# Scaling node features in fp32, rounding four tiles to fp16 at once and subtracting four tiles in one instruction

**Profile.** One profiled execution on the slowest core, in us unless ns is written; L12 is line 12 of the kernel. 1 busy time (PEld: TensorE's weight loads), 2 busy tenths in 40 slices (PEclk: granted clock), 3 DMA queues, 4 the chain that ended last, 5 costly groups with the idle time before them and its releaser, 6 DMA issues.

```text
span 71.3 us, 1055 instructions; the slowest of 8 cores (69.9 to 71.3 us)
## 1 busy us (share of the span) xinstructions
PE 44.2 (62%) x251; PEld 32.8 (46%) x254; DVE 50.4 (71%) x283; ACT 34.0 (48%) x132; POOL 4.0 (6%) x15
## 2 busy tenths in 40 slices
PE   0000709999999998399899979988889300030000
PEld 0000709899999896399334544333537200020000
DVE  0050999970999811999999999999825788947500
ACT  0600080998397590479654599300030557991000
POOL 5000430000000000020000020000000000001300
PEclk9999999999999999999999999999999965555555
DMA  0799999899999999998930000000000000000040
GB/s 0 188 171 260 257 368 245 129 165 170 147 165 175 179 165 165 156 175 156 184 74 0 5 0 0 0 0 0 0 9 0 0 0 0 0 0 9 19 134 13
DMA packets 2025, 6.92 MB, mean 97 GB/s; under 512 B 224, under 2 KB 736, under 8 KB 1760
## 3 DMA queue, kind: packets, MB, share of 16 engines
q0 software_dynamic: 288, 4.19, 36.3%
q1 hardware_dynamic: 1440, 2.23, 11.0%
q10 hardware_dynamic: 288, 0.39, 2.4%
HBM read 10.75 MB, written 0.26 MB: 154 GB/s over the span
## 4 chain that ended last, share of the span: by engine, by line
DVE 46%; PE 18%; ACT 16%; DMA 9%; issue 4%; DVEq 1%; SPq 1%; ACTq 0%
DVE sb_arena L537 11%; DVE sb_arena L548 10%; DMA sb_xs<-x 9%; PE bank L776 5%; ACT sb_arena L271 5%; DVE sb_z L388 5%; PE bank L783 5%; DVE sb_stats L384 3%; PE bank L846 2%; PE bank L851 2%; ACT L356 2%; ACT L350 2%; ACT sb_sg L353 2%; PE bank L811 1%; PE bank L805 1%
## 5 line engine op out<-in xcount | busy, mean ns | idle before, releaser
L805 PE MATMUL bank<-sb_arena 128*128 128x512 bf16 x61 | 16.1, 407 | 1.1 <-DVE sb_arena L537 0.8
L783 PEld LDWEIGHTS bank<-sb_probe,sb_zT 128*128 128x128 f32 x64 | 14.5, 333 | 0.2 <-ACT sb_zT L279 0.2
L783 PE MATMUL bank<-sb_probe,sb_zT 128*128 128x24 f32 x64 | 14.1, 375 | 0.0
L271 ACT ACTIVATE sb_arena<-sb_z 128x127 f32<-128x127 f32 x30 | 8.8, 297 | 8.7 <-DVE sb_z L388 8.7
L384 DVE BATCH_NORM_STATS2 sb_stats<-sb_xs 128x6 f32<-128x128 f32 x32 | 8.0, 284 | 6.2 <-DMA sb_xs<-x 6.2
L805 PEld LDWEIGHTS bank<-sb_arena 128*128 128x128 f16 x64 | 6.1, 106 | 8.9 <-DVE sb_arena L537 2.2
L548 DVE TENSOR_SCALAR sb_arena<-sb_raw,sb_pw 128x512 bf16<-128x512 bf16 x32 | 10.1, 350 | 0.0
L300 ACT ACTIVATE sb_arena<-sb_z,sb_gs 128x127 f16<-128x127 f32 x32 | 9.6, 386 | 0.7 <-DVE sb_gs L519 0.7
L537 DVE SCALAR_TENSOR_TENSOR sb_arena<-sb_z,sb_gs,sb_arena 128x127 f16<-128x127 f32 x32 | 9.7, 351 | 0.0
L776 PE MATMUL bank<-sb_idf,sb_z 128*128 128x128 f32 x32 | 8.6, 430 | 1.6 <-DVE sb_z L388 1.6
L388 DVE TENSOR_SCALAR sb_z<-sb_xs,sb_nmean 128x128 f32<-128x128 f32 x32 | 7.8, 282 | 0.0
(11 more groups left out here) (123 smaller groups left out, 55.2 us busy)
## 6 DMA issues: line engine op xcount, KB each, us to landing
sb_raw<-adj POOLq DMA_DIRECT2D x2, 2048.0 KB, 23.7
sb_xs<-x SPq DMA_DIRECT2D x7, 256.0 KB, 8.3
sb_w_all<-weights ACTq DMA_DIRECT2D x1, 257.0 KB, 6.3
out<-sb_res SPq DMA_DIRECT2D x2, 128.0 KB, 3.0
sb_xs<-x ACTq DMA_DIRECT2D x1, 128.0 KB, 3.1
sb_xs<-x SPq DMA_DIRECT2D x1, 128.0 KB, 3.0
```

Source lines behind the costliest of these rows:

```text
L271: last = act.activation(zsq[:, t, 1:F], z[:, t, 1:F], ACT.Square, accum_out=s[:, t:t + 1])
L783: last = pe.matmul(pProbe[t // (TILES // 2)][:, t % (TILES // 2), :], zT[:, g % 2, k * P:(k + 1) * P], probe[:, :], start=True, stop=True)
L805: return pe.matmul(pAgg[:, :], features, edges, start=start and t == 0, stop=stop and t == TILES - 1)
```

**Starting point.**

- median of 3 runs: 73.2 us (72.99 to 77.38)
- profiled execution: 73.11 us, span of its slowest core 71.3 us
- spans of the 8 cores: 69.9 to 71.3 us
- busy in the span: PE 44.2, DVE 50.4, ACT 34.0, POOL 4.0 us
- share of the chain that ended last: DVE 46%, PE 18%, ACT 16%, DMA 9%, issue 4%
- L300 (ACT, 128x127 to f16): x32, 9.6 us busy
- L537 (DVE, 128x127 to f16): x32, 9.7 us busy, 11% of the chain
- L548 (DVE, 128x512 masks): x32, 10.1 us busy, 10% of the chain

**Task.**

```python
h = relu(layernorm(x))
logx = logmap0(h)
tmp = concat([0, logx[:, 1:] @ W_gcn])
h_in = logmap0(proj(expmap0(tmp)))
h = h_in @ W_att
e = h @ a_att[:F] + (h @ a_att[F:]).T
att = softmax(where(adj > 0, e, -9e15), axis=1)
h_prime = att @ h                       # the sum over neighbours
out = x + expmap0(sigmoid(logmap0(proj(elu(h_prime)))))
```

**Modification.** There is a new fp32 buffer `full` for two chunks. ScalarE writes the scaled tiles of a chunk there (four instructions of 127 columns), waits for itself, and rounds all four tiles (508 columns) to fp16 in one instruction. VectorE subtracts the fp16 chunk from `full` in one instruction of 508 columns. `hi_ready` now counts chunks, not tiles; a chunk's buffer is written again once the subtraction of the chunk two before is done. The column operations that stood between the four remainders of a chunk now follow its one subtraction.

```diff
+        full = sb("full", [P, 2, CT, F])
@@ high(n), ScalarE
                 if n in PARTS:
                     act.wait_ge(g_ready, part(n) + 1)
-                for t in range(n * CT, (n + 1) * CT):
-                    act.activation(ghi[:, t, 1:F], z[:, t, 1:F], ACT.Copy, scale=gs[:, t:t + 1]).then_inc(hi_ready, 1)
+                if n >= 2:
+                    act.wait_ge(lo_ready, n - 1)
+                for k in range(CT):
+                    t = n * CT + k
+                    last = act.activation(full[:, n % 2, k, 1:F], z[:, t, 1:F], ACT.Copy, scale=gs[:, t:t + 1])
+                last.then_inc(full_ready, 1)
+                act.wait_ge(full_ready, n + 1)
+                act.activation(ghi[:, n * CT:(n + 1) * CT, 1:F], full[:, n % 2, :, 1:F], ACT.Copy).then_inc(hi_ready, 1)
@@ low, VectorE
-            def low(n, t):
-                if t == 0:
-                    dve.wait_ge(g_ready, part(n) + 1)
-                    dve.wait_ge(hi_ready, (n + 1) * CT)
-                t += n * CT
-                ins = dve.scalar_tensor_tensor(glo[:, t, 1:F], z[:, t, 1:F], gs[:, t:t + 1], ghi[:, t, 1:F],
-                                               ALU.mult, ALU.subtract)
-                if t % CT == CT - 1:
-                    ins.then_inc(lo_ready, 1)
+            def low(n):
+                dve.wait_ge(hi_ready, n + 1)
+                tiles = slice(n * CT, (n + 1) * CT)
+                dve.tensor_tensor(glo[:, tiles, 1:F], full[:, n % 2, :, 1:F], ghi[:, tiles, 1:F],
+                                  ALU.subtract).then_inc(lo_ready, 1)
@@ chunks 0 to 3, VectorE
                 for t in range(n * CT, (n + 1) * CT):
                     masks(t)
                     next(between, None)
-                for t in range(CT):
-                    low(n, t)
+                low(n)
+                for _ in range(CT):
                     next(between, None)
@@ chunk n, TensorE
                 for t in range(n * CT, (n + 1) * CT):
-                    pe.wait_ge(hi_ready, t + 1)
+                    pe.wait_ge(hi_ready, n + 1)
                     pe.wait_ge(masks_ready, t + 1)
                     neighbours(t, ghi[:, t, :], mask[:, t, :], True, False)
```

More of the change, by code:

```diff
@@ L165, in layer @@
         iq_ready, q_stored = sem("iq_ready"), sem("q_stored")
-        hi_ready, lo_ready, masks_ready = (sem(n) for n in ("hi_ready", "lo_ready", "masks_ready"))
+        full_ready, hi_ready, lo_ready, masks_ready = (sem(n) for n in (
+            "full_ready", "hi_ready", "lo_ready", "masks_ready"))
         bad_ready, bad_made, flag_ready = sem("bad_ready"), sem("bad_made"), sem("flag_ready")
```

**Estimate beforehand.** VectorE was taken to set the time where the change acts. Five remainders saving 0.4 us each give 2.0 us, less 0.9 lost before `gs`, so 73.2 - 1.1 = 72.1 us, range 71.2 to 73.7.

**Outcome.** Run time went down by 1.1%.

| | before | after |
|---|---|---|
| median of 16 runs | 73.98 us | 72.69 us |
| ratio of the kernel after to the one before | | 0.989 (95% interval 0.985 to 0.992) |
| profiled execution, span of its slowest core | 73.11, 71.3 us | 72.34, 70.6 us |
| spans of the 8 cores | 69.9 to 71.3 us | 68.8 to 70.6 us |

In some runs of either kernel the slowest core takes up to 10 us longer; the ratio leaves these runs out, so it is not the quotient of the two medians. Of the 73.2 us that the forecast started from, the ratio makes a gain of 0.83 us, with the interval 0.57 to 1.08 us. The forecast said 1.1 us, 1.5%. The gain is small but larger than the uncertainty of the measurement.

The account below looks back on a forecast made before the run.

Parts of the forecast that it names:

- a change of under 2%: Whole kernel: time within 2% of before, chance 0.62; faster by over 2% had 0.25, slower by over 2% 0.13.
- 0.4 us a chunk and 1.7 us: VectorE: one subtraction for four remainders saves 0.4 us a chunk; after `gs` a chunk needs 1.05 + 0.65 = 1.7 us.
- TensorE's sums start as soon as the last remainder is done: End of VectorE's masks and remainders after `gs`: TensorE's sums follow the last remainder at once; no size given.
- The last subtraction ends near 49.8 instead of 50.9: Last chunk on VectorE: `ghi` near 48.7, last masks near 49.0, last subtraction ending near 49.8 us instead of 50.9.
- five shorter remainders less the delay of `gs`: VectorE's net gain: five remainders after the turn give 5 x 0.4 = 2.0 us, less 0.9 lost before, 1.1 us.
- A loss in chunks 0 to 3, `gs` 0.9 us later: First half: ScalarE has 2.4 us more work against 1.5 us idle, so `gs` comes about 0.9 us later, near 41.2.
- Column operations in a row eat what the single subtraction saves: VectorE, chunks 0 to 3: successive column operations take 0.2 us instead of 0.1, eating the 0.4 us a chunk.
- The tail behind it: Part of the kernel behind the sums: claimed not to change.
- ScalarE 1.8 us a chunk, nearly equal to VectorE: After `gs`: ScalarE needs 1.2 + 0.6 = 1.8 us a chunk, VectorE 1.7, two nearly equal rates.
- The strongest way to the other side: Costlier whole-chunk handoffs: ScalarE 2.2 us a chunk, `gs` 2 us late, kernel 74.1 us; no chance of its own given.

**Why the prediction was close, and which step failed.**

- **The size.** Forecast were 1.1 us, 1.5%, with the largest chance on a change of under 2%; measured was a ratio of 0.989 (0.985 to 0.992), which is 0.83 us (0.57 to 1.08) of 73.2. The direction is the forecast's and the gain is outside its noise, but it is a quarter smaller than forecast.
- **The main cause of the gain: VectorE has less to do where it sets the pace.** One subtraction of 508 columns holds it 0.60 us where four remainders took 1.05, and a chunk among chunks 4 to 7 takes 1.65 us instead of 2.10. The forecast had 0.4 us a chunk and 1.7 us. With the change in chunks 4 to 7 alone and four of TensorE's large matmuls left out, the sums start 1.79 us earlier, just 4 x 0.45.
- **The step that failed: "TensorE's sums start as soon as the last remainder is done".** That was read from the kernel before and kept for the one after; TensorE's own work was put at nothing. Behind chunk 3's remainders TensorE has 32 large matmuls of 0.22 us and eight small ones before the sums, 7.17 us on the profiled core. Before the change VectorE needed four chunks of 2.10 us in that stretch, 8.4, and hid them; now it needs 6.6, and the sums start 0.58 us after the last subtraction. With four of the large matmuls left out the sums start 0.06 us behind it, at 18.36 us from the start of VectorE's first mask (median of the cores) instead of 18.89; the same cut in the kernel before moves nothing (19.71 both times, ratio 1.001, 0.997 to 1.004 in the larger timing). So 0.53 us went to a new limit.
- **"The last subtraction ends near 49.8 instead of 50.9": it ended at 49.50, better than forecast.** The forecast's sum, five shorter remainders less the delay of `gs`, was 5 x 0.4 - 0.9 = 1.1 us. With measured terms it is 5 x 0.45 - 0.89 = 1.36, and the last subtraction ends 1.35 us earlier (18.31 us from the first mask instead of 19.66). That this part was 0.25 us too small and TensorE's 0.53 was missing partly cancelled; that the result came as near as 0.3 us is in part luck.
- **"A loss in chunks 0 to 3, `gs` 0.9 us later": the number was met, by other parts than forecast.** `gs`, the scale that holds the second batch's weights, came 0.89 us later, counted from the start of VectorE's first mask. (On the profiled core before it starts at 40.19 us; the forecast's 40.28 is the instruction behind it, and nothing rests on the difference.) On the way to it ScalarE computes roots and then logarithms for VectorE. The forecast let ScalarE overrun the 1.5 us that it had idled before the roots, by 0.9 us. The traces show no overrun: ScalarE still idles 0.23 us there, waiting for VectorE, and using up its idle time cost nothing. What comes late is the roots' input, by 0.70 us: VectorE now waits 0.6 us for the rounding of chunk 0, which it gets only whole, where it waited 0.03 before. Then the rounding of chunk 3 stands between the roots and the logarithms, which take 2.19 us from the roots instead of 1.53, 0.66 more. So the logarithms are 1.36 us late. From them to `gs` it is 1.69 us instead of 2.16, which gives 0.47 back. This reading is the same on all 8 cores, but no run took the wait for chunk 0 away by itself. With ScalarE's part alone, where VectorE still subtracts tile by tile, the logarithms are 1.48 us late and `gs` 1.33.
- **"Column operations in a row eat what the single subtraction saves": true up to the roots, wrong behind the logarithms.** From the start of the first subtraction to the roots' input it is 3.63 us instead of 3.50, so nothing is left there of the saving. Behind the logarithms the columns in a row are quicker, and that is most of the 0.47 us: with ScalarE's part alone, where they are spread, `gs` comes at 10.26 instead of 9.82. In all the loss in chunks 0 to 3 costs 0.45 us at the last subtraction: with chunks 0 to 3 as before it ends at 17.86 us instead of 18.31.
- **The account, at the start of the sums:** VectorE's saving in chunks 4 to 7, 1.79 us, less 0.44 for the delay in chunks 0 to 3, less 0.53 for TensorE, gives 0.82 us. The start moved from 19.71 to 18.89, 0.82 us, and the time by 0.83 (0.57 to 1.08). The tail behind it did not change, as forecast.
- **"ScalarE 1.8 us a chunk, nearly equal to VectorE":** it took 1.83 us against 1.65, and its lead of 0.73 us in chunk 4 was down to 0.20 in chunk 7. It did not limit chunks 4 to 7; by that trend it would have in a longer run of chunks, which no run here has. The strongest way to the other side, 2.2 us a chunk on ScalarE, did not come about. Its 74.1 us also lay above the forecast's own range, which ended at 73.7.

What stays open: how much of the time of the whole kernel the loss in chunks 0 to 3 is worth. With the change in chunks 4 to 7 alone the ratio was 0.987 (0.982 to 0.993), and the trace shows why no more can be told: the sums start between 18.44 and 19.19 us by core, as TensorE's backlog differs, and the slowest core counts.

**What to carry to other kernels.**

When an engine that sets the pace gets faster, add up what the next engine has to do from the last point where both were level, here 7.17 us of TensorE behind chunk 3's remainders against VectorE's 6.6; the gain ends at the larger of the two sums, even where the other engine seemed to be waiting all the time. Joining small instructions saves their fixed part on one engine (1.05 us became 0.60), but the helper that feeds it then hands over late: look at the first joined piece, where nothing is in stock yet (0.6 us of waiting here), and at every later job that stands behind the added work, not only at the helper's idle time in total. Split a small measured change by equal points in the traces of all cores: here they agreed within 0.1 us, but for TensorE's backlog, where two timings of the same kernel differed by 0.8%.

**What the runs showed of the hardware.**

TensorE's large matmuls ran at two paces in the same stage while the profile listed a granted clock of 1.00 for both. In the kernel after, fp32 probe matmuls, then weight loads of single tiles, each ahead of one matmul of 512 columns:

```profile
30.60 3.45 PE L786 MATMUL bank<-sb_probe,sb_zT 128*128 128x24 f32 x16
...
34.70 0.15 PEld L808 LDWEIGHTS bank<-sb_arena 128*128 128x128 f16 x1 [0.28 <-issue]
35.13 0.15 PEld L808 LDWEIGHTS bank<-sb_arena 128*128 128x128 f16 x1 [0.28 <-issue]
...
38.11 0.15 PEld L808 LDWEIGHTS bank<-sb_arena 128*128 128x128 f16 x1 [0.28 <-issue]
```

The same core by stretches; PEclk, the granted clock, is the third number from the right, and behind it stands the busy share of the DMA engines:

```profile
core 6: us, PE busy (x) PEld busy (x) DVE busy (x) ACT busy (x) POOL busy (x), PEclk, DMA share, GB/s
...
37.30:38.50 1.20, 1.20 (x4) 0.41 (x3) 0.94 (x7) 1.17 (x6) 0.00 (x0) 1.00 0.01 0
...
42.90:49.50 6.60, 6.42 (x42) 3.14 (x40) 6.60 (x22) 5.63 (x16) 0.09 (x1) 1.00 0.00 0
```

The slow pace is 0.43 us a matmul, 512 columns at 1.2 GHz; from 39.0 us on and in the run of 28 it is 0.22, near 2.4 GHz. Transfers do not explain it, as from 37.3 to 38.5 us, still at the slow pace, the DMA share was 0.01. Before the slow stretch TensorE had been busy with fp32 probe matmuls, started 0.21 us apart. The slow pace lasted to about 37.3 us on the profiled core of the kernel before and to 38.5 on that of the kernel after, and it differs by core within a run; this is the backlog that core 7 carried in the run with the change in chunks 4 to 7 alone. The Trainium skill, page "TensorE: Matmul & The Clock Gate", section "Part 1: The HAM clock gate", says that the number of slow matmuls of one kernel varies from run to run, and that recorded clock events have been seen to be unreliable on trn2. The slow pace beside a granted 1.00 agrees with the second; for the first, the runs here show that the number also differs between the cores of one run: with the change in chunks 4 to 7 alone, core 6 did 11 recorded large matmuls in 3.92 us, core 7 12 in 5.29. Why the pace was low there, no run tested.
